# Attention scores from operands stacked over 64 partitions through DRAM, in one-pass f32r, with ScalarE's queue for the high parts

## The chip, the cores and the metric

One Trainium2 chip, one core of it. The metric is the time of one execution on the device, in microseconds (us). The kernel before takes 1923.42 us, the median of three runs (1921.57 to 1924.56).

## The reference

A batch of 64 images and texts goes through patch embedding, one block of causal attention and one feed-forward block:

```python
h = patches(x) @ W_embed + b_embed + pos          # 196 rows of 256 per image
h = concatenate([h, txt], axis=1)                 # S = 228 rows
n = layernorm(h)
q, k, v = n @ Wq.T, n @ Wk.T, n @ Wv.T            # 16 heads of 16
p = softmax(where(causal, -inf, q @ k.T / 4))     # 228 x 228 per head
h = h + (p @ v) @ Wo.T + bo
h = h + ternary_linear(gelu(ternary_linear(layernorm(h), w_up)), w_down)
```

`ternary_linear` divides its input by its root mean square and multiplies by weights of -1, 0 and 1. Everything is float32, and Wq and Wk are scaled up by 8, so scores are large and need more than one bf16 pass.

## The kernel before, in words

**Pairs and steps.** The 64 images are worked on as 32 pairs. One step `t` holds four pairs at different stages: pair t is embedded, normalized and projected to queries and keys (the flag `A`), the score rows of pair t-1 are formed (`Bm`), the softmax and context of pair t-2 (`Cc`), and output projection and feed-forward of pair t-3 (`Dd`). A step has six rounds, k = 0 to 5. The order of instructions on each engine is written out by hand in one function `step` per engine, with semaphores between them; nothing reorders it. Before the end, `ending` drains the last pairs.

**Scores.** The 228 rows of an image are two blocks of R = 114. A round forms one group of score *rows* (queries stationary, keys moving) to take each query's maximum over its keys, and one group of score *columns* (keys stationary, queries moving), in which the maximum is already subtracted inside the matmul, so that ScalarE can take the exponential straight from PSUM. All of this shares one PSUM tensor `score` of four banks, one per value i = 0 to 3: rows, their reduction on VectorE (`maxima_unit`, L1057 to L1062), columns, their exponential on ScalarE (`exponential`, L742), rows of the next round. A group has three entries (two blocks of 114 and one of 228 moving columns) where `third` is 0 or 2, and two of 228 where it is 1; each entry is four matmuls, one for each i.

**Operands.** A head has 16 dimensions, and a matmul takes 32 partitions (`quad(i)`), two heads of which one is masked to zero: `qm` holds queries for even and odd heads, made by ScalarE with a mask as scale (`queries`, L767), `km` the keys, even heads by VectorE (`keys`, L1093), odd ones by ScalarE (`odd_keys`, L773). In the spare lanes the keys hold -1 and the queries get the maximum: the maxima are transposed on TensorE (`maxima_rows`, L580) and multiplied into the spare lanes by VectorE (`maxima_in_queries`, L1071). Operands are plain float32, and the profile counts each such matmul as two instructions. Four matmuls run beside each other, one for each quarter of the partitions. The causal mask is added to the rows by small bf16 matmuls `cmask,idm` of 32 partitions, 16 in a group.

**Other products.** Elsewhere a float32 operand is split into a high part, rounded to `float32r`, and the rest, and three one-pass matmuls are added (`three`); the page prints these operands as f32. The narrowest of them has 256 moving columns. Nearly all matmuls go through helpers, so L352 stands for nearly all.

**Banks.** The dense products rotate through three PSUM banks by their index in `DENSE`; `emptied` gives the semaphore of the engine that reads the bank's previous product.

**DMA.** All DMAs are issued by SyncE in one order: the next pair's pixels in two halves (L279), the text (L327), four `repack` calls per pair that move the context and its row sums between partitions (L312, L313), and two stores of the result (L295).

Of the kernel before, what the change touches and what calls it, by code (L numbers as in the profile page):

```python
# [34 lines left out]
ROWS = [[(0, 1, 0), (1, 0, 2), (0, 0, 3)], [(1, 1, 0), (2, 1, 2)], [(3, 1, 0), (3, 0, 2), (2, 0, 3)]]  # L56
# [9 lines left out]
DENSE = [("o", 0), ("o", 1), ("v", 0), ("pix", 0), ("pix", 1), ("pix", 2), ("pix", 3), ("pix", 4),  # L66
# [6 lines left out]
       "ss": 3, "dn": 3, "mt": 1}  # L73
# [4 lines left out]
ENDING = ([(P, "o", 0), (P, "o", 1), (P, "x2t", 0), (P, "x2t", 1)] + [(P, "up", m) for m in range(8)]  # L78
# [4 lines left out]
SEQUENCE = [(t - LAG[name], name, k) for t in range(NPAIR + 1) for name, k in DENSE  # L83
            if name != "spare" and 0 <= t - LAG[name] < NPAIR] + ENDING


def build(nc, x, txt, w_embed, b_embed, pos, wqkvo, bo, w_upT, w_downT, out):
    with ExitStack() as ctx:
# [3 lines left out]
        def sem(name):  # L92
# [4 lines left out]
        idm = sb("idm", [128, R + 96], BF16)  # L97
        cmask = sb("cmask", [128, R + 96], BF16)
# [9 lines left out]
        pix = sb("pix", [PROWS, PCOLS // 2], F32)  # L108
# [11 lines left out]
        qm = sb("qm", [128, 2, 2, 2, T2], F32)  # L120
        km = sb("km", [128, 2, 2, 2, T2], F32)
        pmask = sb("pmask", [128, 2], F32)
        tmpm = sb("tmpm", [128, 2, 4], F32)
        spare = sb("spare", [128, 2], F32)
        minus = sb("minus", [128, 2], F32)
        vp = sb("vp", [R, 3, 2, H, VW], F32)

        mx = sb("mx", [R, 2, 2, 128], F32)
        pr = [sb(f"pr{i}", [R, 4, 4 * R], F32) for i in range(2)]
        rs = sb("rs", [128, 2, S], F32)  # L130
        cxraw = sb("cxraw", [128, 4 * T2], F32)
        cx = cxraw[:, 0:2 * T2].rearrange("p (c s) -> p c s", c=2)
        raw = cxraw[:, 2 * T2:4 * T2].rearrange("p (k y s) -> p k y s", k=2, y=2)
        xn = sb("xn", [R, 4 * D], F32)
# [20 lines left out]
        kmf = km[:].rearrange("p a b c d -> p (a b c d)")  # L155
        stage_e, stage_a = kmf[:, 0:1536], kmf[:, 1536:3584]
        stage_u = h[:, 2:4].rearrange("p a b -> p (a b)")
        pixel_halves = [pix[:], sq[0:PROWS].rearrange("p a b -> p (a b)")[:, 0:PCOLS // 2]]
        stage_d = [cxraw[:, 0:1024],
                   gl[:].rearrange("p a b -> p (a b)").bitcast(F32)[:, 0:1024]]  # L160
        onesf = acc[:, 0:128]
        brow = xn[:, 0:D]
        fold = rs[:, 0, 0:32]
# [9 lines left out]
        s_cx = [sem(f"s_cx{i}") for i in range(2)]  # L173
        s_apart = sem("s_apart")
# [4 lines left out]
        a = {n: sem("a_" + n) for n in ["ro", "pix", "emb", "xt", "q", "v0", "exp", "raw", "km",  # L179
                                        "ct", "x2t", "gelu", "sq", "w", "xn", "xn2"]}  # L180

        v = {n: sem("v_" + n) for n in ["pix", "h", "st1", "mv1", "nb", "acc", "ve1", "ve2", "rm2", "sc2", "rms", "cx", "xt", "km",
                                        "max", "mq", "rs", "ones", "ct", "h2", "st2",
# [13 lines left out]
        def apart(eng):  # L197
# [7 lines left out]
                    "ss": v["ss"], "dn": v["fin"], "mt": v["mq"]}  # L205
# [4 lines left out]
        def emptied(pair, name, k):  # L210
# [4 lines left out]
            for before, other, j in reversed(SEQUENCE[:m]):  # L215
                if DENSE.index((other, j)) % 3 == DENSE.index((name, k)) % 3:
                    if other == "qk":
                        return (a["km"], count(2, before, j // 2 + 1)) if j % 2 else (a["q"], count(4, before, j + 2))
# [11 lines left out]
        def score_emptied(t, k, columns):  # L230

            m, back = 2 * k + (1 if columns else 0) - 1, 0
            while back < 3:
# [6 lines left out]
                elif live(t - back - 1):  # L240
                    return v["max"], count(ROUNDS, t - back - 1, m // 2 + 1)
# [1198 lines left out]
```

## Time and profile before

| | |
|---|---|
| span of the profiled execution | 1923.1 us |
| its own mean TensorE clock | 0.986 of full speed |
| median of the three timed runs | 1923.42 us |
| PE (matmul) busy | 1847.9 us, 96% |
| DVE busy | 1573.7 us, 82% |
| ACT busy | 1310.0 us, 68% |
| POOL busy | 732.6 us, 38% |
| DMA | 93.54 MB, mean 49 GB/s |

Busy shares are of the span. The chain that ended last is followed back from the last instruction; shares in it are of time on the path. In a timeline, a row is a run of equal instructions with its start, and the difference of two starts is what the first of them cost the engine (the printed duration of a matmul contains its way through the array and overlaps the next one).

### The profile page before, as it was taken

To read this page: it belongs to the slowest core of one execution; us is meant where nothing else is said; L and a number is where in the kernel's file an instruction comes from. 1 tells how busy PE (TensorE), PEld (TensorE's weight loads), DVE (VectorE), ACT (ScalarE), POOL (GpSimd) and SP (SyncE) were. 2 spreads that over 40 slices of the span, in tenths; PEclk is the share of its full clock that TensorE was granted. 3 is DMA by queue.
4 is the path that set the end of the run, shared out by engine and by line. 5 is a ranking of instruction groups with operands and counts; after the bars stand their busy time and mean duration, and the time that the engine had idled before them with its cause. 6 is when DMAs were issued, how large, how long until landed. Compare 5 with 4: busy or idle time off the path is not lost.

```text
span 1923.1 us, 57163 instructions
## 1 busy us (share of the span) xinstructions
PE 1847.9 (96%) x24066; PEld 1553.9 (81%) x24066; DVE 1573.7 (82%) x2687; ACT 1310.0 (68%) x1920; POOL 732.6 (38%) x649
## 2 busy tenths in 40 slices
PE   5779999999999999999999999999999999999886
PEld 4668888888888888888888888888888888888765
DVE  4678888888888888888888888888888888888866
ACT  3447776676776677777677777667677767777643
POOL 1123433444333444333444343344433344434333
PEclk8899999999999999999999999999999999999988
DMA  5111112111112111112211111211111211111010
GB/s 143 30 45 33 54 54 57 53 39 45 44 53 58 53 52 40 35 52 58 56 54 39 34 54 53 57 53 43 43 41 53 58 52 55 40 33 41 29 36 25
DMA packets 66102, 93.54 MB, mean 49 GB/s; under 512 B 10082, under 2 KB 59718, under 8 KB 65592
## 3 DMA queue, kind: packets, MB, share of 16 engines
q1 hardware_dynamic: 65848, 89.90, 16.6%
q8 instruction: 191, 3.13, 0.7%
q14 instruction: 63, 0.52, 0.1%
HBM read 45.03 MB, written 14.94 MB: 31 GB/s over the span
## 4 chain that ended last, share of the span: by engine, by line
PE 89%; issue 3%; ACT 3%; DVE 3%; DMA 1%; POOL 1%; SPq 0%; POOLq 0%; ACTq 0%; DVEq 0%
PE dense L352 49%; PE score L352 23%; PE pvps L352 8%; PE dense L370 3%; PE dense L409 3%; PE dense L398 2%; PE dense L580 2%; ACT vp L784 1%; ACT pr L742 1%; DMA sq<-x 1%; DVE mx L1057 1%; POOL acc L1341 0%; ACT xn L791 0%; DVE pT_lo L1005 0%; DVE mx L1062 0%
## 5 line engine op out<-in xcount | busy, mean ns | idle before, releaser
L1329 POOL TENSOR_SCALAR_AFFINE_SELECT pr<-pr 114x1368 f32<-114x1368 f32 x190 | 253.0, 1332 | 514.6 <-ACT pr L742 514.5
L742 ACT ACTIVATE pr<-score 114x1824 f32<-114x1824 f32 x190 | 321.0, 1690 | 59.4 <-PE score L352 59.0
L1029 DVE TENSOR_TENSOR gl<-g 128x456 f16<-128x456 f32 x256 | 227.1, 935 | 19.8 <-ACT g L751 19.3
L1341 POOL TENSOR_TENSOR acc<-acc,sq 128x456 f32<-128x456 f32 x190 | 233.6, 1229 | 22.8
L1057 DVE TENSOR_REDUCE mx<-score 114x4 f32<-114x912 f32 x192 | 211.5, 1101 | 25.4 <-PE score L352 25.3
L352 PE MATMUL dense<-wdn,g 128*114 128x256 bf16 x992 | 228.5, 278 | 1.5 <-ACT g L751 1.1
L352 PE MATMUL dense<-wdn,gl 128*114 128x256 bf16 x992 | 223.2, 273 | 0.0
L352 PE MATMUL score<-qm,km 32*114 32x228 f32 (+1 forms) x4096 | 203.8, 324 | 15.9 <-DVE mx L1059 7.9
L352 PE MATMUL score<-km,qm 32*114 32x228 f32 (+1 forms) x4096 | 202.7, 323 | 7.0 <-ACT pr L742 7.0
L352 PEld LDWEIGHTS score<-qm,km 32*114 32x114 f32 x4096 | 156.9, 174 | 60.0 <-issue 50.7
L1015 DVE RECIPROCAL rs<-rs 128x228 f32<-128x228 f32 x128 | 200.4, 1565 | 4.4 <-DMA cxraw<-cxraw 4.4
L352 PEld LDWEIGHTS score<-km,qm 32*114 32x114 f32 x4096 | 155.9, 174 | 38.7 <-issue 16.0
L352 PE MATMUL pvps<-pr,vp 114*32 114x228 f32 x4048 | 174.7, 313 | 2.2 <-POOL pr L1329 1.7
L751 ACT ACTIVATE g<-dense 128x456 f32<-128x456 f32 x256 | 141.6, 553 | 26.0 <-PE dense L352 23.6
L352 PEld LDWEIGHTS pvps<-pr,vp 114*32 114x32 f32 x4048 | 110.2, 109 | 52.6 <-issue 6.3
L718 ACT ACTIVATE pT_hi<-dense 128x420 fp32r<-128x420 f32 (+1 forms) x192 | 90.9, 538 | 83.7 <-PE dense L370 83.4
L811 ACT ACTIVATE cxraw<-pvps 128x456 f32<-128x456 f32 x128 | 70.0, 547 | 111.3 <-PE pvps L352 111.2
L1005 DVE TENSOR_TENSOR pT_lo<-dense,pT_hi 128x420 fp32r<-128x420 f32 (+1 forms) x192 | 99.4, 559 | 55.5 <-ACT pT_hi L718 55.5
L352 PE MATMUL dense<-pT_hi,we_hi 128*128 128x392 f32 x384 | 141.4, 368 | 3.3 <-DVE pT_lo L1005 2.4
L1347 POOL TENSOR_TENSOR pw<-ve,exps 114x8 f32<-114x8 f32 x32 | 53.0, 1656 | 239.5 <-DVE ve L1245 239.5
L759 ACT ACTIVATE sq<-g 128x456 f32<-128x456 f32 x256 | 142.0, 582 | 3.2 <-POOL acc L1341 3.2
L352 PE MATMUL dense<-xT_hi,wup 128*128 128x456 f16 x512 | 141.5, 358 | 1.0 <-DVE xT_lo L1009 1.0
(145 smaller groups left out, 4540.6 us busy)
## 6 DMA issues: line engine op xcount, KB each, us to landing
pix<-x SPq DMA_DIRECT2D x32, 588.0 KB
sq<-x SPq DMA_DIRECT2D x32, 588.0 KB
rs<-cxraw SPq DMA_DIRECT2D x256, 57.0 KB, 2.0
cxraw<-cxraw SPq DMA_DIRECT2D x256, 57.0 KB, 2.0
out<-h SPq DMA_DIRECT2D x64, 228.0 KB
h<-txt SPq DMA_DIRECT2D x32, 64.0 KB, 4.7
km<-wqkvo SPq DMA_DIRECT2D x1, 1024.0 KB, 14.4
h<-w_upT SPq DMA_DIRECT2D x1, 1024.0 KB, 14.9
```

The costliest lines, as they stand in the source:

```text
L352: return nc.tensor.matmul(*args, **kw)
L718: act(dst, src, ACT.Copy).then_inc(a["pix"], 1)
L742: act(probs(pair, q), score[0:R, :, 0:4 * R], ACT.Exp, scale=float(HD) ** -0.5).then_inc(a["exp"], 1)
L751: act(g[:, m], bank_of("up", m)[:, 0:T2], ACT.Gelu).then_inc(a["gelu"], 1)
L759: act(sq[:, m % 4], g[:, m], ACT.Square).then_inc(a["sq"], 1)
L811: act(raw[:, k % 2].rearrange("p y s -> p (y s)"), pvps[:, 0:T2], ACT.Copy).then_inc(a["raw"], 1)
L1005: tt(lo, src, hi, ALU.subtract).then_inc(v["pix"], 1)
L1015: nc.vector.reciprocal(rs[:, k % 2], rs[:, k % 2]).then_inc(v["rs"], 1)
L1029: tt(gl[:, m], g[:, m], hi_view(g[:, m]), ALU.subtract).then_inc(v["gl"], 1)
L1057: nc.vector.tensor_reduce(mx[:, m, 1, x:128:32], score[0:R, :, 0:2 * R], AX.X, ALU.max)
L1329: nc.gpsimd.affine_select(out=blocks, in_=blocks, compare_op=ALU.is_ge, fill=0.0, base=0, pattern=[[0, 4], [0, n], [1, R]], channel_multip ...
L1341: tt(acc[:], sq[:, 0] if m == 1 else acc[:], sq[:, m % 4], ALU.add).then_inc(p["acc"], 1)
```

## The change

Each head's query and key are stacked four deep over 64 partitions (16 dimensions times 4), so that one f32r matmul adds the three products of high and low parts, and the fourth entry carries maximum times -1. The stacking is done by DMA through DRAM tensors `spill` and `mspill`. High parts are sent to DRAM by ScalarE's own queue (`spill_highs`), low parts by SyncE (`spill_and_stack`). Queries, keys and masks (`qm`, `km`, `pmask`) go; `qs` and `ks` hold three images each. Score rows shift by one round: step t forms the last group of pair t-2 in round 0 and groups 0 to 4 of pair t-1 in rounds 1 to 5. `maxima_rows` of the second image moves to round 0 of the next step, that of the first from round 2 to round 3. The masks become 8 matmuls of 64 partitions. Columns of Wq and Wk are permuted on the host.

```diff
-DENSE = [("o", 0), ("o", 1), ("v", 0), ("pix", 0), ...
-         ("up", 4), ("up", 5), ("up", 6), ("up", 7), ("mt", 0), ("emb", 1), ("ht", 0), ("ht", 1), ("v", 1),
-         ... ("qk", 3), ("mt", 1)]
+DENSE = [("o", 0), ("o", 1), ("mt", 1), ("v", 0), ("pix", 0), ...
+         ("up", 4), ("up", 5), ("up", 6), ("up", 7), ("emb", 1), ("ht", 0), ("ht", 1), ("v", 1), ("mt", 0),
+         ... ("qk", 3)]
+        qs = sb("qs", [128, 3, 8, S], F32R)
+        ks = sb("ks", [128, 3, 8, S], F32R)
+        spill = nc.dram_tensor("spill", (2, 2, 128, 4, T2), F32, kind="Internal").ap()
+        mspill = nc.dram_tensor("mspill", (2, 32, S), F32, kind="Internal").ap()
+        def rows_of(t, k):
+            return (t - 1, k - 1) if k else (t - 2, ROUNDS - 1)
 # SyncE
+            def spill_and_stack(pair, m):
+                if began(pair - 1):
+                    for b in range(2):
+                        sp.wait_ge(s_stack[b][m], count(32, pair - 1, 32))
...
+                for j in range(2):
+                    sp.wait_ge(v["qk"], count(4, pair, 2 * m + j + 1))
+                    apart(sp)
+                    sp.dma_start(spill[j, m, :, 1 + j], part_words[1][2 * m + j]).then_inc(s_spill[j][m], 16)
+                for j in range(2):
+                    sp.wait_ge(s_spill[j][m], count(32, pair, 32))
+                    apart(sp)
+                    stack(pair, 0, j, m)
+            def stack(pair, b, j, m):
...
+                sp.dma_start((qs, ks)[j][:, n, 4 * m:4 * m + 4].bitcast(F32),
+                             spill[j, m, :, :, b * S:b * S + S].rearrange("(w q) c s -> (q c) w s", q=32)
+                             ).then_inc(s_stack[b][m], 16)
+            def maxima_out(pair, b):
+                sp.wait_ge(a["mrows"], count(2, pair, b + 1))
...
+                sp.dma_start(mspill[b], mrows[:]).then_inc(s_mspill, 16)
+            def maxima_to_stack(pair, b):
+                sp.wait_ge(s_mspill, count(32, pair, 16 * (b + 1)))
+                apart(sp)
+                sp.dma_start(qs[3::32, place(pair, b)].bitcast(F32),
+                             mspill[b].rearrange("(j t) s -> j t s", j=4)).then_inc(s_max, 16)
                 if live(t - 2):
-                    for k in range(4):
-                        repack(t - 2, k)
+                    maxima_out(t - 2, 1)
+                    repack(t - 2, 0)
+                    maxima_to_stack(t - 2, 1)
+                if live(t - 1):
+                    for m in range(2):
+                        for j in range(2):
+                            stack(t - 1, 1, j, m)
+                if live(t - 2):
+                    repack(t - 2, 1)
+                    repack(t - 2, 2)
+                if live(t - 1):
+                    maxima_out(t - 1, 0)
+                    maxima_to_stack(t - 1, 0)
+                if live(t - 2):
+                    repack(t - 2, 3)
...
                 store_result(t - 3, (hs + 1) % 4, 1)
+                if live(t):
+                    for m in range(2):
+                        spill_and_stack(t, m)
 # TensorE
                 if third == 0:
-                    eng.wait_ge(v["mq"], count(2, pair, b + 1))
+                    eng.wait_ge(s_max, count(32, pair, 16 * (b + 1)))
...
                     for i in range(4):
-                        last = mm(score[0:R, i, slot * R:(slot + 2 - kb) * R], km[quad(i), buf, m, par, c0:c0 + R],
-                                  qm[quad(i), par, buf, m, c0:b * S + S], start=True, stop=True,
+                        tile = 2 * r + i // 2
+                        last = mm(score[0:R, i, slot * R:(slot + 2 - kb) * R], ks[half(i), n, tile, kb * R:kb * R + R],
+                                  qs[half(i), n, tile, kb * R:S], start=True, stop=True, skip_group_check=True)
...
+                if third < 2:
+                    eng.wait_ge(s_stack[b][third], count(32, pair, 32))
...
-                for j in range(4):
+                for j in range(2):
                     for i in range(4):
...
+                    if Cc and k == 0:
+                        maxima_rows(t - 2, 1)
...
                     if Bm and k == 3:
                         values(t - 1, 1)
+                        maxima_rows(t - 1, 0)
 # ScalarE
+            def queries_keys_hi(pair, j):
...
+                act(part_words[0][j].bitcast(F32R), bank_of("qk", j)[:, 0:T2], ACT.Copy).then_inc(a["qk"], 1)
+            def spill_highs(pair, m):
...
+                for j in range(2):
+                    eng.wait_ge(a["qk"], count(4, pair, 2 * m + j + 1))
+                    high = part_words[0][2 * m + j]
+                    eng.dma_start(spill[j, m, :, 0:3 - j:2 - j],
+                                  bass.AP(tensor=high.tensor, offset=high.offset, ap=[high.ap[0], [0, 2], [1, T2]])
+                                  ).then_inc(s_spill[j][m], 16)
+            def maxima_rows(pair, b):
...
+                act(mrows[:], bank_of("mt", b)[0:32, 0:S], ACT.Copy).then_inc(a["mrows"], 1)
...
-                        queries(t, u, 0)
-                        odd_keys(t, u, 0)
+                        queries_keys_hi(t, 0)
+                        queries_keys_hi(t, 1)
+                        spill_highs(t, 0)
                     exponential(*columns_of(t, k))
 # VectorE
-            def maxima_in_queries(pair, buf, b):
...
+            def maxima_parts(pair, b):
...
+                nc.vector.tensor_copy(hi.bitcast(F32R), whole).then_inc(v["mhi"], 1)
+                eng.wait_ge(v["mhi"], count(2, pair, b + 1))
+                tt(lo.bitcast(F32R), whole, hi, ALU.subtract).then_inc(v["mparts"], 1)
+            def queries_keys_lo(pair, j):
...
+                tt(part_words[1][j].bitcast(F32R), bank_of("qk", j)[:, 0:T2], part_words[0][j],
+                   ALU.subtract).then_inc(v["qk"], 1)
```

The high parts lie in `xT2` and `xn`, the low parts in `gl`, all of them tiles of the feed-forward stage; `parts_free` makes their next writers wait for the four spills.

## Rows read from the trace of the kernel before

**Rows 1.** The page: busy time, share of the span and instructions by engine.
```profile
PE 1847.9 (96%) x24066; PEld 1553.9 (81%) x24066; DVE 1573.7 (82%) x2687; ACT 1310.0 (68%) x1920; POOL 732.6 (38%) x649
```
**Rows 2.** Busy time in one step: stretch, length, busy (instructions), clock, DMA share, GB/s.
```profile
1001.93:1058.95 57.02, 56.95 (x754) 47.98 (x753) 48.36 (x84) 40.82 (x61) 22.93 (x20) 1.00 0.18 49
```
**Rows 3.** TensorE's timeline, rounds 0 and 1: start, duration, instruction.
```profile
1004.65 1.05 PE L352 MATMUL score<-qm,km 32*114 32x228 f32 x24
1005.63 0.37 PE L352 MATMUL dense<-wa_hi,aT_hi 128*114 128x256 f32 x1
...
1008.54 1.04 PE L352 MATMUL score<-km,qm 32*114 32x228 f32 x16
1009.40 0.42 PE L352 MATMUL score<-cmask,idm 32*114 32x228 bf16 x16
...
1013.87 1.05 PE L352 MATMUL score<-qm,km 32*114 32x228 f32 x24
```
**Rows 4.** Weight loads by shape (stationary partitions * columns): busy, mean ns, idle.
```profile
L352 PEld LDWEIGHTS score<-qm,km 32*114 32x114 f32 x4096 | 156.9, 174 | 60.0 <-issue 50.7 <-DVE mx L1062 6.5 <-ACT pr L742 2.2
...
L352 PEld LDWEIGHTS pvps<-pr,vp 114*32 114x32 f32 x4048 | 110.2, 109 | 52.6 <-issue 6.3 <-POOL pr L1329 1.9 <-POOL km L1329 0.6
```
**Rows 5.** TensorE's timeline, end of round 5 and start of the next step.
```profile
1047.98 1.05 PE L352 MATMUL score<-km,qm 32*114 32x228 f32 x24
1048.85 0.52 PE L352 MATMUL score<-cmask,idm 32*114 32x342 bf16 x16
1049.30 0.47 PE L352 MATMUL dense<-aT_hi,wa_hi 128*128 128x456 f32 x1
...
1055.53 0.55 PE L580 MATMUL dense<-ident,mx 114*128 114x114 f32 x4
1056.02 1.05 PE L352 MATMUL score<-km,qm 32*114 32x228 f32 x24
```
**Rows 6.** VectorE and ScalarE groups that go, or resemble what comes.
```profile
L1071 DVE SCALAR_TENSOR_TENSOR qm<-dense,spare,qm 128x456 f32<-128x456 f32 x128 | 82.0, 680 | 0.7 <-PE dense L580 0.7
L1093 DVE TENSOR_SCALAR km<-dense,pmask,minus 128x456 f32<-128x456 f32 x64 | 48.1, 752 | 54.2 <-PE dense L352 54.2
L1009 DVE TENSOR_TENSOR aT_lo<-dense,aT_hi 128x456 fp32r<-128x456 f32 x64 | 37.6, 627 | 9.6 <-ACT aT_hi L722 9.5
L767 ACT ACTIVATE qm<-dense,pmask 128x456 f32<-128x456 f32 x128 | 75.0, 641 | 95.4 <-PE dense L352 95.3
```
**Rows 7.** TensorE's timeline in round 3, from the mask to the context products.
```profile
1031.09 1.09 PE L398 MATMUL dense<-ident,hT 128*114 128x128 f32 x8
...
1033.53 1.37 PE L352 MATMUL pvps<-pr,vp 114*32 114x228 f32 x32
```
**Rows 8.** VectorE's timeline beside it, second reduction of the rows, then next work.
```profile
1032.80 1.10 DVE L1062 TENSOR_REDUCE mx<-score 114x8 f32<-114x912 f32 x1
1033.82 1.27 DVE L1084 TENSOR_TENSOR h<-dense,posb 114x512 f32<-114x512 f32 x2
```
**Rows 9.** SyncE's queue at the end of a step: start and duration of each issue.
```profile
1048.10 0.49 SPq L279 DMA_DIRECT2D sq<-x  x1
1048.63 0.76 SPq L295 DMA_DIRECT2D out<-h  x2
```
**Rows 10.** DMA queues and issues of the whole run: KB each, us to landing.
```profile
q1 hardware_dynamic: 65848, 89.90, 16.6%
...
rs<-cxraw SPq DMA_DIRECT2D x256, 57.0 KB, 2.0
...
h<-txt SPq DMA_DIRECT2D x32, 64.0 KB, 4.7
```
**Rows 11.** DMA rate in 40 slices of 1045 to 1062 us.
```profile
GB/s 0 0 39 129 114 30 2 137 120 135 135 0 186 270 320 169 101 104 123 145 145 145 145 145 145 111 12 0 0 39 0 0 0 0 0 219 84 236 386 275
```
**Rows 12.** A wait of TensorE in the last steps (in brackets, with its releaser).
```profile
1848.52 1.77 PE L352 MATMUL score<-qm,km 32*114 32x228 f32 x16 [2.23 <-DVE mx L1062]
```
**Rows 13.** The 4 us after it: stretch, length, busy, granted clock, DMA share, GB/s.
```profile
1848.52:1852.52 4.00, 4.00 (x29) 0.57 0.16 55
```

More of the change, by code:

```diff
@@ L82 @@
 SPARE_BANK = {"dn": 0, "ss": 2}
-SEQUENCE = [(t - LAG[name], name, k) for t in range(NPAIR + 1) for name, k in DENSE
-            if name != "spare" and 0 <= t - LAG[name] < NPAIR] + ENDING
+SEQUENCE = [(t - lag(name, k), name, k) for t in range(NPAIR + 1) for name, k in DENSE
+            if name != "spare" and 0 <= t - lag(name, k) < NPAIR] + ENDING
 def build(nc, x, txt, w_embed, b_embed, pos, wqkvo, bo, w_upT, w_downT, out):
@@ L239, in score_emptied @@
                         return a["exp"], count(ROUNDS, pair, q + 1)
-                elif live(t - back - 1):
-                    return v["max"], count(ROUNDS, t - back - 1, m // 2 + 1)
+                else:
+                    pair, q = rows_of(t - back, m // 2)
+                    if live(pair):
+                        return v["max"], count(ROUNDS, pair, q + 1)
                 m -= 1
@@ L340, in step @@
                 store_result(t - 3, (hs + 1) % 4, 1)
+                if live(t):
+                    for m in range(2):
+                        spill_and_stack(t, m)
             steps(step)
@@ L497, in quad, with half @@
                 return slice(32 * i, 32 * i + 32)
+            def half(i):
+                return slice(64 * (i % 2), 64 * (i % 2) + 64)
             def scores_columns(pair, q, emptied_by):
@@ L833, in step @@
                         reorder(t, 1)
+                    if Cc and k == 0:
+                        maxima_rows(t - 2, 1)
                     if A and k == 1:
@@ L898, in ending @@
                 exponential(L, 2)
+                maxima_rows(L, 1)
                 unscaled(L, 0)
@@ L1046, in moments, with maxima_unit @@
                     eng.bn_aggr(mv[:, j], st[:, j]).then_inc(s_mv, 1)
[L1048 to L1049 removed]
+            def maxima_unit(pair, q, parts=(0, 1)):
+                if not live(pair):
+                    return
+                b, third = divmod(q, 3)
                 if 0 in parts:
[L1051 to L1057 removed]
+                    eng.wait_ge(pe["s"], count(ROUNDS, pair, q + 1))
+                    if q == 0 and began(pair - 1):
+                        eng.wait_ge(v["mparts"], count(2, pair - 1, 2))
+                    elif q == 3:
+                        eng.wait_ge(v["mparts"], count(2, pair, 1))
+                    nc.vector.tensor_reduce(mx[:, 1, 4 * (0, 1, 3)[third]:4 * (0, 1, 3)[third] + 4], score[0:R, :, 0:2 * R],
+                                            AX.X, ALU.max)
@@ L1314, in _ @@
                                     pattern=[[-1, 128]], channel_multiplier=1).then_inc(p["w"], 1)
-            for i in range(4):
+            for i in range(2):
                 eng.wait_ge(p["w"], 3 + i)
-                rows = cmask[32 * i:32 * i + 32]
-                nc.gpsimd.affine_select(out=rows, in_=rows, compare_op=ALU.is_ge, fill=NEG, base=96,
-                                        pattern=[[-1, R + 96]], channel_multiplier=1).then_inc(p["w"], 1)
+                rows = cmask[64 * i:64 * i + 64]
+                nc.gpsimd.affine_select(out=rows, in_=rows, compare_op=ALU.is_ge, fill=NEG, base=0,
+                                        pattern=[[-1, R]], channel_multiplier=1).then_inc(p["w"], 1)
             eng.wait_ge(v["w"], 1)
```

285 lines of the change are left out of this document (150 added, 135 removed), and 2 rows, old and new, of the table DENSE.

## The prediction

> **What bounds the kernel now.** The busy line comes first [rows 1]: PE 96% of the span, DVE 82%, ACT 68%. A share over the whole run hides how a step goes, so the windows view is asked for one steady step, from one issue of the pixel load to the next [rows 2]: 57.02 us long, PE busy 56.95 of it. TensorE has no gap to fill; only fewer or shorter matmuls, or a new gap, can move the step, and there are 32 pairs. DVE stands at 48.36 us and ACT at 40.82 us in the same step. The profiled execution's span, 1923.1 us, is the median of the timed runs (1923.42) within 0.02%, so the sum is made against 1923.1. What this measurement can tell from no change is about 0.2%, 4 us.
>
> **Score matmuls.** A group of score rows costs TensorE 0.86 to 0.87 us from its start to that of the mask, with three entries or with two [rows 3, 5]; a group of columns costs 0.98 us [rows 3]. Both move 16 x 114 columns, plain float32 in four passes, four quarters at once: 16 x 114 x 4 / 4 / 2.4 GHz = 0.76 us, and some 0.11 us of overhead (0.22 for columns). The new groups move the same columns in one pass but only two halves at once: 16 x 114 / 2 / 2.4 = 0.38 us. That is one end. The other is the weight load. Float32 loads of 114 columns take 174 ns and of 32 columns 109 ns [rows 4]: 65 ns for 82 columns, 0.79 ns a column, so 114 columns occupy the loader about 90 to 95 ns. A group with three entries has 12 loads, on two halves: 0.57 us; a group with two entries has 8: 0.38 us. Per step that gives 8 groups x (0.76 - 0.57) + 4 x (0.76 - 0.38) = 3.0 us, against 12 x 0.38 = 4.6 us if loads never bind. Below: were loads not hidden behind the same half's matmuls, a group would cost 0.95 us, and nothing would be gained. I take 3.0, since the loads' spacing is read from rows.
>
> The Trainium skill (TensorE: Matmul & The Clock Gate, section LDWEIGHTS) says that a load's time goes with the columns of the weights and not with the partitions they fill, columns / 1.2 in ns: by it a load of 114 costs an estimated 95 ns however deep the stack is. The rows' slope agrees. By a rule of cost per partition the 3.0 would be 4.6.
>
> **Masks and transposes.** A mask group is 16 matmuls on four quarters, 792 columns each, now 0.45 us [rows 5]; it becomes 8 on two halves, 984 columns each: 192 / 2.4 = +0.08 us, for the two-entry ones 128 / 2.4 = +0.05; per step 4 x 0.08 + 2 x 0.05 = +0.4. Four transposes of the maxima cost 0.49 us [rows 5] and become two, twice a step: -0.5. Together nothing. TensorE's own work: -3.0 us a step (bounds -4.6 and 0).
>
> **VectorE and ScalarE.** DVE loses four products into the queries, 4 x 0.68, and two keys, 2 x 0.75, and gains four low parts, 4 x 0.63 [rows 6], and small copies of maxima, about 0.8: -0.9 us in all; it is not relieved, and at 47.5 us not yet the bound of a 54 us step. ACT loses 4 x 0.64 [rows 6] and two odd keys, gains four copies, two rows of maxima and four DMA issues. ACT issues none now; SyncE's cost 0.38 to 0.6 us each [rows 9], so +2.0 us, bounds 0.2 and 2.4. ACT has 16 us free per step, but in the turn of the step its issues stand between the last copies, two pixel reorderings and the exponential of round 0: I cost that 0.3 us a step on TensorE (0 to 1).
>
> **Round 3, a new wait.** The first image's maxima are now transposed in round 3, behind the hidden rows and `values` only. From the mask's end to there TensorE has 33.53 - 31.09 = 2.4 us of work [rows 7]. VectorE must by then have done two reductions, 1.02 us each, and two small copies, about 0.6, and, since `mt` 0 now takes the bank that `ht` 0 left, the first half of `hidden` too, 0.64 us [rows 8], which stands behind them in its order: 2.0 + 0.6 + 0.64 + 0.3 for semaphores = 3.6. TensorE stands for 1.2 us (0.5 to 2). Behind it wait context products, columns, and all of `down`.
>
> **The turn of the step, where the cover runs out.** Let E be the end of the second query/key product, 1055.53 [rows 5]. What must follow, in SyncE's order: low parts m=1, wait for all spills of m=1, two stacks, pixels of the next pair, text, `maxima_out`, one `repack`, `maxima_to_stack`; columns of round 1 wait for that. Old TensorE time from E to these columns: 1013.87 + 57.02 - 1055.53 = 15.4 us [rows 3, 5]; less 0.7 for the shorter groups and matmuls moved: 14.7.
>
> The rings move 89.90 MB in 16.6% of 1923.1 us, 319 us [rows 10]: 288 KB/us at full use. One m sends two high parts twice over (2 x 456 KB) and two low (2 x 228 KB): 1368 KB, 4.75 us; its two stacks for the first image 912 KB, 3.2 us. Backlog ahead of `maxima_out`: 2 x (4.75 + 3.2) + pixels 588 KB 2.0 + text 0.2 = 18.1 us. It begins about 3 us before E, when the first product's parts are ready, and there meets the pixels and result stores issued at 1048.1 and 1048.6 [rows 9], whose transfer runs at 145 GB/s up to 1055 [rows 11]. So the maxima's rows reach DRAM at E + 15.1 + 1.8 (start and receipt, from the 2.0 us of a 57 KB transfer [rows 10]) = 16.9, and the way back, issue 0.6 and 2.0, ends at E + 19.5. With rates as in the fastest slice, 386 GB/s [rows 11], the backlog is 13.8 us and the end E + 15.2. That text behind the pixels lands after 4.7 us and not 2.0 [rows 10] shows that such a queue is waited out. TensorE stands from E + 14.7: 0.5 to 4.8 us, middle 2.8, which I take. Per pair the change adds two such sides and four more stacks, 6384 KB, 22 us of all rings beside the 10 us now [rows 2]; `repack` of round 0 lies in it too.
>
> A gap has a second price. After a wait of 2.23 us that ended at 1848.5 [rows 12] the granted clock was 0.57 on the mean of 4 us [rows 13], most of it at the level of 1.2 GHz: 4 x 0.43 = 1.7 us lost. With 2.8 us in each step I take it in three steps of four, 1.3 (0 to 1.7).
>
> **The high parts on ScalarE's queue.** They start as soon as they are copied and not behind the stores on SyncE's; bytes stay. The Trainium skill (DMA: Bandwidth & Descriptors, section Issuing engines are not separate DMA queues) says that all issuers end on the same 16 engines and that a second one saves only issue time. Nothing in this trace has two issuers. By the rule the 18.1 us stand; if the queues added up, 1824 KB, 6.3 us, would drop out, and the stall with it.
>
> **Sum.** Per step: -3.0 (TensorE) + 1.2 (round 3) + 0.3 (ScalarE) + 2.8 (maxima through DRAM) + 1.3 (clock) = +2.6. Savings count 32 times, -96; stalls about 31 times, 5.6 x 31 = +174; the constants at the start and the bare way through DRAM in the ending, where no other pairs cover it, about +5. 1923.1 + 83 = 2006 us. The case's own range: with the stall at 0.5 and no loss of clock, 1923.1 - 96 + 31 x 2.0 + 5 = 1894, near which it passes to the next case; with stall 4.8 and clock 1.7, 1923.1 - 96 + 31 x 8.0 + 5 = 2080. I give 1935 to 2090.
>
> **Rivals.**
> 1. The DMAs keep up. TensorE's saving shows, less round 3 and a little: 1923.1 - 32 x 3.0 + 31 x 1.2 + 5 = 1869; with 4.6 per step 1818. For it: DMA share is only 0.18 now [rows 2], the fastest slices exceed the mean rate by a third [rows 11], and no row shows two queues. Against: the chain is E + 15.2 even then. It decides at a landing before E + 14.7. Chance 0.29.
> 2. They cancel: a stall of about 1 us without loss of clock, or VectorE, which waits 57.02 - 48.36 = 8.7 us a step for others and keeps these waits as TensorE gets faster, becomes the pace. 1915 to 1930. Against: its waits are mostly for TensorE. Chance 0.07.
> 3. The one-pass form loses its rate in narrow matmuls. All f32r matmuls here move 256 columns or more, as the first of `values` [rows 3]; 228 and 114 are not shown. At four passes a group costs 1.52 + 0.11 us: (1.63 - 0.87) x 12 = +9 instead of -3.0, some 2006 + 12 x 32 = 2390; at two passes 0.76 us, and the 3.0 are gone, 2102. That would mean the change does not do what it says. Chance 0.06, and 0.04 for a backlog far slower than any row, over 2100.
>
> **How the numbers follow.** Forecast 0.54, rivals 0.29, 0.07, 0.10. Slower by over 0.2%: 0.54 + 0.10 = 0.64; within 0.2%: 0.07; faster: 0.29. Likeliest: 2006. To hold 8 in 10, low reaches into rival 1, 1855, and high to 2090.
>
> **What would show it.** A wait of TensorE's score columns for a DMA in each step, in round 1, of 2 to 4 us, and a clock of 0.5 after it; another of about 1.2 us for VectorE ahead of the maxima's transposes; groups of score matmuls at 0.5 to 0.7 us; DMA share over 0.5; step length near 59.6. PE busy at 96% again with a step of 54 us would prove rival 1; score groups of over 1 us rival 3. Wrong too if SyncE's pixel issue comes earlier than E + 9.

## The result and the profile after

The kernel after takes 2243.75 us, the median of four runs (2236.46 to 2246.8), beside 1923.99 us before: a ratio of 1.1658, 95% interval 1.1638 to 1.1679. It is slower by 320 us. The forecast was slower by 83, with a range that ended at 2090. The profiled execution's span is 2243.2 us.

The page of the kernel after, busy time and DMA queues, against [rows 1] and [rows 10]:

```profile
PE 1869.5 (83%) x18306; PEld 1546.5 (69%) x18306; DVE 1551.4 (69%) x2751; ACT 1291.1 (58%) x1920; POOL 727.3 (32%) x647
DMA packets 258649, 306.84 MB, mean 137 GB/s; under 512 B 19618, under 2 KB 252038, under 8 KB 258168
q1 hardware_dynamic: 223608, 244.02, 37.4%
q10 hardware_dynamic: 34816, 59.78, 7.4%
```

TensorE has 24% fewer instructions and yet is busy 22 us longer, at a mean granted clock of 0.916 instead of 0.986, over a span in which it idles for 374 us. TensorE's waits of the kernel after between 150 and 1750 us (engine, tile and line, releaser: us in total, times, longest):

```profile
PE score L434 <- DMA qs<-mspill: 161.8, 24, 8.2
PE dense L660 <- DVE mparts L1181: 19.4, 24, 0.8
PE dense L660 <- DVE h L1191: 19.2, 23, 1.2
PE score L434 <- DMA ks<-spill: 17.7, 19, 2.2
```

L434 and L660 are matmul and transpose helper calls; L660 is that of `maxima_rows`. There are about 24 steps in this stretch, so each step has one wait of 6.7 us for the maxima that come back through DRAM, and two short ones before the two transposes of the maxima. The last row, 0.7 us a step, is a wait for stacked keys. SyncE's timeline of the kernel after gives the length of a step by its pixel issues; the 6th and the 32nd (start, duration):

```profile
232.17 0.50 SPq L296 DMA_DIRECT2D pix<-x  x1
...
1987.09 0.49 SPq L296 DMA_DIRECT2D pix<-x  x1
```

The same two in SyncE's timeline of the kernel before:

```profile
203.69 0.34 SPq L279 DMA_DIRECT2D pix<-x  x1
...
1686.13 0.34 SPq L279 DMA_DIRECT2D pix<-x  x1
```

26 steps take 1754.9 us instead of 1482.4: 67.50 us a step against 57.02 [rows 2]. That is 272 of the 320 us; 28 lie ahead of the 6th issue, where the first full steps are stretched as well, and 19 behind the 32nd.

**One wait, followed.** E, the end of the second query/key product, is at 1026.93 in this step (the row at 1026.10, four matmuls of 0.207 us). TensorE's timeline of the kernel after, round 0 to the stalled columns:

```profile
1026.10 0.99 PE L434 MATMUL dense<-aT_lo,wa_hi 128*128 128x456 f32 x4
1027.13 0.82 PE L434 MATMUL score<-ks,qs 64*114 64x228 f32 x12
1027.79 0.59 PE L434 MATMUL score<-cmask,idm 64*114 64x342 bf16 x8
1028.30 0.38 PE L434 MATMUL dense<-wa_hi,ct_hi 128*114 128x256 f32 x1
...
1032.43 0.41 PE L660 MATMUL dense<-ident,mparts 114*128 114x114 f32 x2 [0.81 <-DVE mparts L1181]
1032.77 1.37 PE L434 MATMUL pvps<-prall,vp 114*32 114x228 f32 x32
1034.08 0.82 PE L434 MATMUL score<-qs,ks 64*114 64x228 f32 x12
...
1051.26 1.41 PE L434 MATMUL score<-qs,ks 64*114 64x228 f32 x12 [7.91 <-DMA qs<-mspill]
1052.60 0.69 PE L434 MATMUL dense<-pT_hi,we_hi 128*128 128x392 f32 x1
```

The columns were due at E + 16.4 (1051.26 - 7.91) and start at E + 24.3. Behind the stall everything runs at half speed: 1.34 us from the start of the 12 columns to the next row instead of 0.75 when undisturbed. SyncE's timeline of the same kernel shows what lay in front of the maxima:

```profile
1033.15 0.81 SPq L349 DMA_DIRECT2D spill<-gl  x2
1038.79 0.37 SPq L361 DMA_DIRECT2D qs<-spill  x1
1039.40 0.37 SPq L361 DMA_DIRECT2D ks<-spill  x1
1039.82 0.49 SPq L296 DMA_DIRECT2D pix<-x  x1
1040.35 0.39 SPq L393 DMA_DIRECT2D h<-txt  x1
1040.93 0.32 SPq L372 DMA_DIRECT2D mspill<-mrows  x1
...
1048.89 0.54 SPq L378 DMA_DIRECT2D qs<-mspill  x1
```

Between the low parts (1033.15) and the stacks (1038.79) SyncE only waits until the parts have reached DRAM. `mspill<-mrows` is issued at E + 14.0 and its landing lets SyncE go on at 1048.89, 8.0 us later. The same transfer in round 3 of that kernel has only the four 57 KB transfers of a `repack` shortly ahead of it and is answered in 1.7 us:

```profile
1010.82 0.45 SPq L372 DMA_DIRECT2D mspill<-mrows  x1
1012.48 0.54 SPq L378 DMA_DIRECT2D qs<-mspill  x1
```

The windows of the kernel after, from three us before E, in stretches cut at these issues (length, PE, PEld, DVE, ACT, POOL, clock, DMA share, GB/s):

```profile
1030.93:1034.93 4.00, 3.19 (x53) 2.34 (x53) 3.90 (x9) 2.86 (x4) 0.00 (x0) 1.00 1.01 286
1034.93:1038.93 4.00, 3.77 (x43) 3.40 (x44) 1.95 (x10) 3.44 (x5) 3.02 (x2) 1.00 0.68 236
1038.93:1040.93 2.00, 2.00 (x24) 1.91 (x19) 1.94 (x4) 1.02 (x2) 0.00 (x0) 1.00 0.43 95
1040.93:1048.89 7.96, 2.42 (x41) 1.78 (x39) 2.72 (x9) 2.85 (x6) 0.00 (x0) 0.86 0.78 212
...
1023.93:1048.89 24.96, 18.33 (x211) 15.38 (x209) 16.29 (x36) 15.14 (x23) 4.03 (x3) 0.96 0.80 246
...
1051.26:1056.00 4.74, 4.74 (x23) 4.53 (x24) 0.37 (x1) 1.75 (x2) 1.38 (x1) 0.50 1.01 317
1056.00:1064.00 8.00, 7.63 (x53) 4.67 (x52) 6.00 (x9) 6.62 (x12) 0.22 (x2) 0.94 0.24 72
```

The DMA engines are full, then 0.68 busy while SyncE waits, 0.43 while it issues stacks, pixels and text, and 0.78 until the maxima's rows are answered. Over the whole 24.96 us they are 0.80 busy. The last two lines are TensorE's price after the stall: all of 4.74 us at a granted clock of 0.50, that is 1.2 GHz, and 0.94 on the mean of the next 8 us.

### The profile page after: what moved, and what is told of

Read it like the earlier page. It is cut to its first block, busy times and chain, and to the rows that moved or that the text cites. A ratio compares the mean times of both kernels' runs of the same rounds, so it can differ in the third digit from the quotient of the medians.

```text
span 2243.2 us, 47531 instructions
## 1 busy us (share of the span) xinstructions
PE 1869.5 (83%) x18306; PEld 1546.5 (69%) x18306; DVE 1551.4 (69%) x2751; ACT 1291.1 (58%) x1920; POOL 727.3 (32%) x647
## 3 DMA queue, kind: packets, MB, share of 16 engines
q10 hardware_dynamic: 34816, 59.78, 7.4%
## 4 chain that ended last, share of the span: by engine, by line
PE 38%; DMA 31%; DVE 16%; ACT 6%; issue 5%; SPq 4%; POOL 0%; ACTq 0%; DVEq 0%; POOLq 0%
PE dense L434 24%; DMA spill<-gl 18%; DMA mspill<-mrows 9%; PE score L434 7%; DVE gl L1133 6%; PE pvps L434 4%; DMA qs<-mspill 4%; DVE crs L1119 2%; PE dense L491 2%; DVE gl L1203 2%; DVE mx L1168 2%; ACT sq L838 1%; ACT g L830 1%; SPq L361 1%; DVE h L1191 1%
## 5 line engine op out<-in xcount | busy, mean ns | idle before, releaser
L1441 POOL TENSOR_SCALAR_AFFINE_SELECT prall<-prall 114x1368 f32<-114x1368 f32 x190 | 243.2, 1280 | 786.6 <-ACT prall L821 786.6
L821 ACT ACTIVATE prall<-score 114x1824 f32<-114x1824 f32 x190 | 321.7, 1693 | 264.0 <-PE score L434 244.0
L434 PE MATMUL score<-qs,ks 64*114 64x228 f32 (+1 forms) x2048 | 167.3, 298 | 216.4 <-DMA qs<-mspill 205.9
L434 PEld LDWEIGHTS score<-qs,ks 64*114 64x114 f32 x2048 | 136.6, 198 | 263.1 <-DMA qs<-mspill 214.8
L1119 DVE RECIPROCAL crs<-crs 128x228 f32<-128x228 f32 x128 | 201.0, 1570 | 152.1 <-DMA crs<-crs 152.1
L434 PE MATMUL dense<-wdn,g 128*114 128x256 bf16 x992 | 228.4, 278 | 1.5 <-ACT g L830 1.1
L434 PE MATMUL dense<-wdn,gl 128*114 128x256 bf16 x992 | 223.2, 273 | 0.0
L434 PE MATMUL score<-ks,qs 64*114 64x228 f32 (+1 forms) x2048 | 153.4, 280 | 43.9 <-DMA ks<-spill 23.3
L434 PEld LDWEIGHTS score<-ks,qs 64*114 64x114 f32 x2048 | 123.6, 180 | 88.2 <-ACT prall L821 39.0
L434 PE MATMUL pvps<-prall,vp 114*32 114x228 f32 x4048 | 178.1, 317 | 0.9 <-POOL prall L1441 0.9
L434 PE MATMUL dense<-pT_hi,we_hi 128*128 128x392 f32 x384 | 163.4, 425 | 3.1 <-DVE pT_lo L1109 2.2
L434 PE MATMUL dense<-pT_hi,we_lo 128*128 128x392 f32 x384 | 151.4, 394 | 0.0
L434 PE MATMUL dense<-pT_lo,we_hi 128*128 128x392 f32 x384 | 150.5, 392 | 0.0
L434 PEld LDWEIGHTS pvps<-prall,vp 114*32 114x32 f32 x4048 | 111.7, 111 | 53.5 <-issue 9.1
L434 PE MATMUL dense<-xT_hi,wup 128*128 128x456 f16 x512 | 142.3, 360 | 5.4 <-DVE xT_lo L1113 5.2
```

The lines of the kernel that those rows point to most:

```text
L434: return nc.tensor.matmul(*args, **kw)
L821: act(probs(pair, q), score[0:R, :, 0:4 * R], ACT.Exp, scale=float(HD) ** -0.5).then_inc(a["exp"], 1)
L1119: nc.vector.reciprocal(rs[:, k % 2], rs[:, k % 2]).then_inc(v["rs"], 1)
L1441: nc.gpsimd.affine_select(out=blocks, in_=blocks, compare_op=ALU.is_ge, fill=0.0, base=0, pattern=[[0, 4], [0, n], [1, R]], channel_multip ...
```

## The experiments

Each is the kernel after with the edit shown; each was timed beside the kernel before (1923.0 to 1923.4 us).

**Which wait is it?** `x1` leaves out the way of the maxima and the waits for it.

```diff
-                    maxima_out(t - 2, 1)
                     repack(t - 2, 0)
-                    maxima_to_stack(t - 2, 1)
...
-                    maxima_out(t - 1, 0)
-                    maxima_to_stack(t - 1, 0)
```

> The maxima are not sent at all: maxima_out and maxima_to_stack are left out, the score columns wait for no DMA, and the exponential takes a hundredth of the scores so that it stays finite. All other DMAs stay, also repack of round 0, in which VectorE waited 5.8 us per step in the changed kernel. Theory A (the way of the maxima is the whole cost): the 7.9 us wait and the lowered clock go, near 10 us per step, so 2244 - 32 x 9.5 = about 1940. Theory B (everything behind the pixels and stacks is late, repack of round 0 as much as the maxima): VectorE's 5.8 us wait stays and comes out at TensorE a round later; 3 to 5 us per step come back, 2085 to 2150.

Measured: 2118.65 us (2107.7 to 2131.67), ratio 1.1019 (1.0971 to 1.1067). The largest wait of VectorE and that of TensorE in x1:

```profile
DVE crs L1109 <- DMA crs<-crs: 167.1, 35, 8.0
...
PE dense L429 <- DVE xT_lo L1103: 122.5, 32, 5.7
```

This is the second theory's range. The maxima's way is worth 125 us, but 195 remain: without it the context's row sums, which `repack` of round 0 sends in the same queue, come too late for VectorE, and TensorE waits for VectorE. Two consumers hang on the same backlog, and taking one away uncovers the other.

**Is it the place in SyncE's order?** `x2` issues pixels and text behind the maxima; `x3` sends the maxima and the first `repack` even ahead of the stacks of m=1.

```diff
+                if live(t - 2):                      # x2: these three ahead of pixels and text
+                    maxima_out(t - 2, 1)
+                    repack(t - 2, 0)
+                    maxima_to_stack(t - 2, 1)
```
```diff
+                if m == 1 and live(pair - 1):        # x3: in spill_and_stack, ahead of the stacks
+                    maxima_out(pair - 1, 1)
+                    repack(pair - 1, 0)
...
+                    maxima_to_stack(t - 2, 1)        # x3: first in the next step
```

> SyncE issues the next pair's first pixels and the text after maxima_to_stack and not ahead of maxima_out. In the forecast's backlog they are 2.2 us of 18.1. Theory A and B: the maxima and repack come some 2 to 3.5 us earlier (two issues of 0.5 us and the transfer), 3 us per step or about 2150. Theory C (the rings are shared in another way and pixels cost more than their bytes): more, up to 6 us per step, 2050.

> SyncE issues maxima_out of the second image and repack of round 0 between the low parts of m=1 and the stacks of m=1, that is before it waits for the spills of m=1; maxima_to_stack stands first in the next step, ahead of the pixels. Bytes are the same. Theory A/B (cost is the place in SyncE's order): the wait of the score columns in round 1 and VectorE's wait for repack nearly go, 8 to 10 us per step: 1925 to 1990. Rival D (cost is the volume: the rings are full in this stretch whatever the order): the maxima still queue behind low parts and stacks in the same rings, and less than 3 us per step come back: over 2150.

Measured: x2 2115.45 us (2108.98 to 2123.17), ratio 1.1001 (1.0969 to 1.1034); x3 2024.7 us (2020.09 to 2037.49), ratio 1.052 (1.0494 to 1.0546). The same bytes in another order give back 128 and 219 of the 320 us. x2 lies between its two theories: pixels and text cost 4.1 us a step, more than the 2.2 of their bytes. x3 is 35 us above the top of its own range. In x2 the maxima's row is answered 4.5 us after its issue (1047.79 to 1052.33) instead of 8.0. TensorE's wait for the maxima falls to 38.6 us in 24 times between 150 and 1750 us in x3.

**ScalarE's queue.** `x5` lets SyncE send the high parts as well.

```diff
-                        spill_highs(t, 0)
-                        spill_highs(t, 1)
...
+                    sp.wait_ge(a["qk"], count(4, pair, 2 * m + j + 1))
+                    apart(sp)
+                    high = part_words[0][2 * m + j]
+                    sp.dma_start(spill[j, m, :, 0:3 - j:2 - j],
```

> Undoes the last part of the change: the high parts are issued by SyncE, ahead of the low parts, and not by ScalarE. Bytes are the same. If a second queue brings nothing but issue time: SyncE's four more issues of 0.5 us come on the way from the last product to the maxima, +1 to +2 us per step, 2275 to 2310. If the queue of ScalarE lets the high parts pass the stores and stacks waiting in SyncE's: +3 us per step or more, over 2340. If ScalarE's issues were what delayed the copies: faster than 2244.

Measured: 2297.18 us (2293.68 to 2300.94), ratio 1.1945 (1.1924 to 1.1966): ScalarE's queue is worth 53 us, 1.7 us in each of 31 steps. SyncE's timeline of x5, where E, reckoned as above from TensorE's row at 1049.15, is at 1049.98:

```profile
1056.01 1.20 SPq L350 DMA_DIRECT2D spill<-xnall  x2
1057.32 2.35 SPq L356 DMA_DIRECT2D spill<-gl  x2
...
1066.01 0.32 SPq L379 DMA_DIRECT2D mspill<-mrows  x1
```

The high parts' issues stand ahead of the low parts and the maxima go out at E + 16.0 instead of E + 14.0: 2.0 us later, near the 2.4 us that the four issues take (0.53 to 0.62 us each on ScalarE in the kernel after). The Trainium skill (DMA: Bandwidth & Descriptors, section Issuing engines are not separate DMA queues) says that a second issuer saves issue time and no transfer time. The 1.7 us agree, and the 6.3 us by which the backlog would have shrunk with queues that add up do not appear.

**Do the engines alone gain?** `x7` leaves out every transfer of the stacking and of the maxima and the waits for them; `qs` and `ks` hold a constant.

```diff
-                    for m in range(2):
-                        spill_and_stack(t, m)
...
-                            stack(t - 1, 1, j, m)
...
-                        spill_highs(t, 0)
```

> All DMAs of the stacking and of the maxima are left out: qs and ks are filled once with a constant, copies of high and low parts, reductions, transposes and the maxima's copies stay on their engines, the score matmuls wait for no DMA. What is left is the change without its way through DRAM. Theory A (the engines' terms of the forecast hold: -3.0 us per step on TensorE, a wait in round 3 of about 1 us): 1923 - 96 + 31 x 1 = 1858, 1845 to 1885. Rival E (the engines' own work and order lose as well, so that DMA is only part of the loss): over 1915.

Measured: 1956.63 us (1954.02 to 1959.21), ratio 1.017 (1.0155 to 1.0186). With the engines' work in this order, even free transfers would leave a loss of 33 us; the engines' terms of the forecast, 1845 to 1885 us, do not hold. TensorE's waits in one step of x7 (1000 to 1060 us):

```profile
PE dense L643 <- DVE h L1173: 0.8, 1, 0.8
PE dense L643 <- DVE mparts L1163: 0.8, 1, 0.8
PE dense L420 <- DVE xT_lo L1095: 0.5, 1, 0.5
PE dense L420 <- DVE gl L1185: 0.3, 1, 0.3
```

The first two stand before the maxima's transposes in rounds 3 and 0. The other two, on VectorE's low parts, are waits that TensorE's shorter matmuls uncovered: the kernel before has none of TensorE's between 150 and 1750 us, and idles 0.07 us in a whole step [rows 2].

**Each remedy on its own and together.** `x6` is x3 with the round-3 transposes behind the context products; `x8` is x3 with the result stores one step later, behind the maxima, and the second half of the pixels ahead of the last `repack`; `z1` is both edits on x3; `z2` also puts the round-0 transposes behind the context products.

```diff
                     weighted_values(*values_of(t, k))
+                    if Bm and k == 3:                # x6, z1, z2
+                        maxima_rows(t - 1, 0)
+                    if Cc and k == 0:                # z2
+                        maxima_rows(t - 2, 1)
```
```diff
-                store_result(t - 3, (hs + 1) % 4, 0)     # x8, z1, z2; the same for half 1
...
+                store_result(t - 4, hs, 0)
```

> x3_maxima_early, and in round 3 TensorE transposes the first image's maxima behind the context products and not ahead of them. In the changed kernel TensorE waited 0.84 us there in every step. If this wait is paid in full: 2025 - 31 x 0.84 = about 1999. If something else is late next (the maxima then reach the columns of round 4 1.3 us later, or VectorE sets the pace): 2015 to 2030.

> x3_maxima_early, and the spills of m=0 find SyncE's rings free: the result stores are issued in the next step behind maxima_to_stack, the second pixel half ahead of the last repack. In x3 the low parts of m=0 landed 7.0 us after their first issue, with the stores (145 GB/s, six engines) issued 4 us before them. Theory (a few rings, full of stores, hold up all the spills, and each hop after them): the landing comes 2 to 3 us sooner, TensorE's waits for qs and ks (2.1 us per step) nearly go and the clock stays up: 1925 to 1965. Rival (volume and the two hops set it, not the stores): 2010 to 2030.

> x3, x6 and x8 together: maxima early, stores later, transposes of round 3 behind the context products. If the gains add: 1900 to 1940, level with the kernel before; the floor is x7_no_spills less 26. If they overlap: 1940 to 1990.

> z1_all_three, and in round 0 too TensorE transposes the maxima behind the context products. In z1 TensorE waited 0.80 us for VectorE there in each step. Paid in full: 1954 - 31 x 0.8 = 1929. If the maxima, 1.3 us later on their way through DRAM, are now late for the columns of round 1: 1945 to 1960.

Measured:

| kernel | median us (range) | ratio (interval) |
|---|---|---|
| x6 | 2001.06 (1994.51 to 2005.84) | 1.0399 (1.0376 to 1.0422) |
| x8 | 1987.69 (1982.31 to 1994.49) | 1.0334 (1.0306 to 1.0361) |
| z1 | 1954.31 (1951.75 to 1960.56) | 1.0154 (1.0137 to 1.0171) |
| z2 | 1946.11 (1943.06 to 1947.92) | 1.0119 (1.0104 to 1.0134) |

Over x3 the two are worth 24 and 37 us, together 70. x6 is at what its wait paid in full would give; x8 and z1 miss the ranges of their hopeful cases (to 1965, to 1940), and z2 lands in the case in which the maxima come late. TensorE's waits between 150 and 1750 us, of z1:

```profile
PE dense L664 <- DVE mparts L1186: 21.8, 27, 0.8
PE score L438 <- DMA qs<-mspill: 19.8, 24, 2.0
```

and of z2:

```profile
PE score L438 <- DMA qs<-mspill: 32.6, 28, 2.5
```

z2 removes the 21.8 us of waits in round 0, and the wait for the maxima grows from 19.8 to 32.6: with the transposes behind 32 context products, 1.3 us later, the maxima start on their way later, and more than half of the gain is given back to the same DMA. Where z2 stands against before is seen from the 6th and 32nd pixel issue:

```profile
221.91 1.36 SPq L296 DMA_DIRECT2D pix<-x  x1
...
1708.06 0.77 SPq L296 DMA_DIRECT2D pix<-x  x1
```

26 steps take 1486.2 us, 57.16 a step, 3.7 us more than before in all; 18.2 us are lost ahead of the 6th issue. They come with the transfers, for y5 below, which has none, reaches its 6th issue at 201.88; which transfer does it was not followed. The steady steps of z2 move over three times the bytes of before, 165 GB/s at a DMA share of 0.53, and TensorE is busy 1441.1 of 1500 us. So the transfers' volume by itself isn't what costs 320 us.

**ScalarE's queue in the better order, and the masks.** `z3` is z2 with x5's edit, `z4` is z2 with the masks of before (16 matmuls of 32 partitions).

```diff
-                for j in range(2):                       # z4
+                for j in range(4):
...
-                        last = mm(o, idm[half(i), 64 - 64 * j:64 - 64 * j + R],
+                        last = mm(o, idm[quad(i), 96 - 32 * j:96 - 32 * j + R],
```

> z2, with the high parts issued by SyncE (as x5 did to the changed kernel, where it cost 53 us). If ScalarE's queue is worth the same whatever the order: z2 + 53, about 1982. If it was worth something only because all hops stood on the path, and SyncE's order now leaves 1 to 2 us of slack: z2 + 0 to 20.

> z2, with the causal masks as before, 16 matmuls of 32 partitions. In the changed kernel a mask group costs 0.51 us (from 0.45) and in round 1 and 4 0.52 (from 0.35): 4 x 0.06 + 2 x 0.17 = 0.6 us per step where 0.42 was forecast. If the old form keeps its cost beside 64-partition scores: -0.6 x 32 = -18 us against z2. If the change between 64 and 32 partitions costs an emptying of the array each time: 0 or slower than z2.

Measured: z3 1998.93 us (1989.28 to 2018.46), ratio 1.0408 (1.0347 to 1.0469), 53 us above its base again, though its runs spread over 29 us, so that this is 43 to 73. z4 1954.34 us (1950.63 to 1955.85), ratio 1.0161 (1.0144 to 1.0178), 8 us slower than z2, where 18 us of gain had been the first guess. TensorE's rows of a group with three entries, in z2, where the next row starts at 1009.81:

```profile
1008.63 0.82 PE L438 MATMUL score<-ks,qs 64*114 64x228 f32 x12
1009.29 0.58 PE L438 MATMUL score<-cmask,idm 64*114 64x342 bf16 x8
```

and in z4, where it starts at 1013.49:

```profile
1012.25 0.82 PE L438 MATMUL score<-ks,qs 64*114 64x228 f32 x12
1013.00 0.55 PE L438 MATMUL score<-cmask,idm 32*114 32x342 bf16 x16
```

The mask group is a little cheaper in the old form, 0.49 us instead of 0.52, but the score group ahead of it costs 0.75 instead of 0.66; with two entries it is 0.43 instead of 0.54 for the mask and 0.61 instead of 0.51 for the scores. Going from matmuls of 64 partitions to matmuls of 32 costs 0.09 to 0.10 us each time. Per step that is 4 x (0.09 - 0.03) + 2 x (0.10 - 0.11) = +0.2 us, about 7 of the 8 us. So the new masks aren't a loss beside 64-partition scores.

**The ceiling.** `y5` is x7 with both transposes behind the context products: no stacking transfer, none of the waits.

> x7_no_spills (no DMA of the stacking and no maxima sent), with both transposes of the maxima behind the context products. TensorE waited 0.80 + 0.83 us there per step: 1957 - 31 x 1.6 = 1906 is what the change gives on the engines when nothing of its DMA is in the way. If VectorE, busy 48 us of 58, is late elsewhere once these waits go: 1920 to 1945, and then no order of the DMAs makes the change faster than the kernel before by more than noise.

Measured: 1900.09 us (1899.81 to 1902.98), ratio 0.9885 (0.987 to 0.9899). That is the first theory, 1906, and a little better. A step is 56.14 us (1459.7 us from the 6th to the 32nd pixel issue). This is the only version below the kernel before, by 23 us, and it is one that no longer stacks its operands. In the best order tried, z2, the transfers cost 46 us, twice that. The windows of y5 (length, busy by engine, clock, DMA share, GB/s):

```profile
200.00:1700.00 1500.00, 1462.33 (x15280) 1203.19 (x15280) 1283.01 (x2277) 1066.15 (x1608) 608.61 (x533) 1.00 0.17 49
```

TensorE is busy 0.975 of a step, 54.73 us, against 56.95 [rows 2]: the new operands save 2.2 us a step, and 1.4 us of idle, where before had 0.07, takes most of that back.

## Why the prediction missed

The direction was as forecast, and so was the place: round-1 columns wait for the maxima in every step, and the clock falls after it. The size of that wait wasn't, nor the gain on the engines. Per step, where the runs isolate each term (x7's 57.88 is from its pixel issues at 208.52 and 1713.44 us):

| term | forecast | measured | from |
|---|---|---|---|
| TensorE's own work | -3.0 | -2.2 | busy per step, y5 |
| small waits uncovered, ScalarE | +0.3 | +1.3 | y5: 56.14 - 57.02 + 2.2 |
| round 3, and round 0 | +1.2, 0 | +1.7 | x7 less y5: 57.88 - 56.14 |
| maxima through DRAM and clock | +2.8 + 1.3 | +9.6 | after less x7: 67.50 - 57.88 |
| sum | +2.6 | +10.4 | |

The 9.6 hold the wait for the maxima, 6.7 on average, the wait for stacked keys, 0.7, to which the prediction gave no price, and the clock.

**Maxima through DRAM, the step that failed.** Forecast: DRAM reached at E + 16.9, queries at E + 19.5, need at E + 14.7, stall 0.5 to 4.8, taken as 2.8. Measured: E + 22.0, E + 24.3, E + 16.4, stall 7.9 here and 6.7 on average. The way back, 2.4 us, was as sized (2.6), and the need came later than forecast, 0.8 of it by the wait ahead of the round-0 transposes. The prediction's own sum gave a stall of 4.8 (E + 19.5 against E + 14.7), and 2.8 was the middle between that and its fast end; from 4.8 it is 4.8 more for the later arrival and 1.7 less for the later need, 7.9. What failed is the backlog ahead of the maxima. It was summed as bytes over rate, as if the rings ran without a gap from E - 3: 18.1 us, and 1.8 for start and receipt, 19.9 in all. It took 25.0, 5.1 more, and the windows above say why:

- Volume, +2.8. 24.96 us at 246 GB/s are 6.14 MB, where 5212 KB, 5.34 MB, had been counted (2280 KB twice, pixels, text). The other 0.80 MB are `repack`, issued behind the maxima in the same stretch, and what was left of the stores and pixels under way at its start, which had been named but left out of the sum.
- Units, +0.9. The sum took 89.90 MB in 319 us as 288 KB/us. The KB of the issues are 1024 bytes and the MB a million (128 issues of 456 KB are the 59.78 MB of q10), so it is 282 GB/s, and the counted bytes need 19.0 us.
- Rate, -1.8. The rings moved 6.14 MB in 20.0 us of full use, 307 GB/s. The fast end of the forecast, at 386, was not reached.
- Gaps, +3.2. At a share of 0.80 the rings stood for 5.0 us, where 1.8 had been allowed. From 1037.50 to 1040.00 their share is 0.18: the stacks may only be issued when the parts have landed in DRAM, and SyncE, which waits for that, issues nothing else meanwhile. In the last 1.89 us it is 0.16, the receipt that the forecast had.

That the place in the order makes most of the loss, with the amount unchanged, is what x8 shows: the same bytes in another order, and 256 of the 320 us are gone. What amount and hops cost in the best order tried is z2 less y5, 46 us.

**The second transfer in the same queue.** The prediction wrote that `repack` of round 0 lies in this backlog and gave it no price. x1 shows it: with the maxima's wait gone, VectorE waits 167 us for it (152 in the kernel after) and TensorE 122 us for VectorE. In the kernel after it lies beside the maxima's wait; without that one, x1 stands 162 us above x7.

**The clock.** Forecast 1.3, at most 1.7, from a wait of 2.23 us [rows 12, 13]. After the wait of 7.9 us TensorE runs 4.74 us at 0.50, 2.4 us lost, and another 8 us at a mean of 0.94, 0.5 lost: 2.9 us. The longer wait isn't all of the reason, for after one of 2.52 us in z2 it loses 6.77 x 0.46 = 3.1:

```profile
1026.23:1033.00 6.77, 6.77 (x40) 6.28 (x42) 0.57 (x1) 3.29 (x5) 1.42 (x1) 0.54 0.37 104
```

So one row was too narrow a base for the term; what sets the loss between 1.7 and 3.1 us isn't shown.

**Round 3 and round 0.** Forecast 1.2 for round 3, measured 0.83 in x7. That VectorE must do `h` first was right. Round 0 has the same chain (second reduction, two small copies, transpose) and 0.81 us of wait, and the prediction gave it no term.

**TensorE's own work.** Score groups came out at 0.66 and 0.51 us for rows (forecast 0.68 and 0.49), 0.75 and 0.61 for columns, which saves 3.2 us a step. Masks cost +0.6, not +0.4: 0.51 and 0.53 instead of 0.45 and 0.35 us. Two transposes take 0.34 us, twice a step, where four took 0.49 and 0.38, so -0.2 and not -0.5. These rows make -2.8; the other 0.6 us up to the -2.2 of busy time aren't assigned. A load's time does not go with the partitions: at 114 columns it is 174 ns at 32 partitions [rows 4], 180 at 64 in the kernel after (177 in y5, whose clock stays at full speed in its steady steps) and 179 at 128 in the kernel before (busy, mean ns, idle; after, then before):

```profile
L434 PEld LDWEIGHTS score<-ks,qs 64*114 64x114 f32 x2048 | 123.6, 180 | 88.2 <-ACT prall L821 39.0
...
L352 PEld LDWEIGHTS dense<-wa_hi,aT_lo 128*114 128x114 f32 x256 | 45.8, 179 | 0.0
```

The Trainium skill (TensorE: Matmul & The Clock Gate, section LDWEIGHTS) lets a load's time go with the weights' columns and not with their partitions, and the three rows agree.

**Starting and ending.** Forecast +5. In z2, where steady steps are nearly level with before, the start alone costs 18 us.

**The rivals.** Rival 1 (DMAs keep up, 1869) needed the maxima by E + 14.7; they came ten us later. Even with free transfers its gain isn't there: x7, which has the round-3 wait that this rival counts, is 88 us above it. Rival 2 put a time near the kernel before on cancelling; the stall was not about 1 us but 6.7, and VectorE, busy 69% of the span, did not become the pace. Rival 3 is refuted in both its forms by the groups of 0.66 and 0.51 us, for two passes over the same columns would need 0.76 at least. That one pass runs at full rate isn't shown: its columns alone would take 0.38. Of the marks named, the wait and the low clock appeared, the wait at twice its size, and the score groups in their range or just above it (0.75 for columns); the wait ahead of the round-3 transposes was 0.8 us and not 1.2; the step was 67.5 us and not 59.6; DMA share was 0.46 and not over 0.5, in steps longer than forecast; the pixels were issued at E + 12.9, not earlier than E + 9.

## What to carry to other kernels

A transfer on which TensorE waits is priced by what stands ahead of it in its issuer's order, waits for landings included: 28.5 KB took 1.7 us behind one `repack` and 8.0 us behind stacks and pixels, and reordering the same bytes changed the whole time by 256 us (x8). A way through DRAM with two dependent hops left the rings idle in between, so bytes over rate was a lower bound, and the share of the rings over the stretch is the thing to ask for. Before such a change is tried, its engines' part is worth sizing with the transfers left out: here it was worth 23 us in the best order tried, less than the 46 us that the transfers cost in theirs.

## What the runs showed of the hardware

- One-pass f32r matmuls of 228 and 114 moving columns on 64 partitions, two halves at once: a group of 12 in 0.66 us and one of 8 over as many columns in 0.51, so that part of the time goes with the number of matmuls and loads.
- Going from matmuls of 64 partitions to matmuls of 32 cost 0.09 to 0.10 us each time (z4 beside z2).
- A stall of 7.9 us was followed by 4.74 us at a granted clock of 0.50 and some 2.9 us lost in all, one of 2.52 us in z2 by a mean of 0.54 over 6.77 us and 3.1 us lost, one of 2.23 us in the kernel before by 1.7 us lost [rows 13], while z1's steady waits of at most 2.0 us left the mean clock between 150 and 1750 us at 1.00.
- Moving four issues a step to ScalarE's queue was worth 53 us in the poor order and 53 (43 to 73) in the good one.
- The rings moved 307 GB/s at full use in the stretch before the stall, 282 on the mean of the kernel before [rows 10].
